# A two-layer decoder on one core: small matrix products moved beside the projections, the cosine product read from PSUM, and four array quarters for one apply

## The chip, the cores and the metric

The kernel runs on one core of one Trainium2 chip. The metric is the device time of one execution in microseconds (us), the median of several runs. TensorE (PE, its weight loads PEld) multiplies matrices into eight PSUM banks, VectorE (DVE), ScalarE (ACT) and GpSimd (POOL) do the rest, and SyncE (SP) issues the transfers. The engines run in order, each its own queue, and wait for one another on semaphores.

## The reference, cut to what matters

A pre-norm decoder of two layers over x of 32 x 56 x 128 and a context of 32 x 1500 x 128. Each layer is self-attention, cross-attention and a feed-forward part with routed experts. The change touches the cross-attentions:

```python
# layer 0: 16 heads of 64; the causal mask leaves the first 56 of the 1500 keys
scores = einsum('bthd,bshd->bhts', q, k) / 8 + causal
ctx = einsum('bhts,bshd->bthd', softmax(scores), v)
out = ctx @ Wo + bo
# layer 1: 16 heads of 8; q and k are rotated by position over all 1500 keys
q, k = q * cos + rotate_half(q) * sin, k * cos + rotate_half(k) * sin
attn = softmax(einsum('bhqd,bhkd->bhqk', q, k) / sqrt(8))
out = einsum('bhqk,bhkd->bqhd', attn, v) @ Wo.T
```

## The kernel before

There are six stages, one after the other, with some steps of a stage put into the loop of the one before it.

**Layer 0's cross-attention** (`l0_xattn`) walks over 16 tiles of two batch rows. In each round of its loop TensorE does the scores of tile t (line 626, 32 products of 56 x 56), turns the softmax of tile t-1 (636), projects queries (570), applies the softmax to the values of tile t-1 (650, 32 products of 64 x 64), projects keys (579), multiplies by Wo (660) and projects values (589). A product of the apply takes 56 rows of the array, in its upper or lower half (r), and 64 columns, left or right. Before the change both halves r are paired with column half r, so two of the array's four quarters work, and one PSUM bank (`C_BANK + g`) takes four of the eight head pairs. ScalarE copies each bank to `CT` (774) once its half of the apply is done. Values are projected to the same two banks.

**Layer 1's cross-attention** (`l1_xattn`) is a loop over 32 batch rows with 12 rounds each, one per 128 keys (`kt`). `order()` lists the steps, and every engine goes through that one list and does its part of each step. A round has the scores of this row's keys (2034, two banks), ScalarE's exponentials of the two banks (2206), and a peak step for a row ahead (2010): scores again, from which VectorE takes the maximum (2127, two banks of four that only the peaks use). In odd rounds two applies follow (2050, bank 3). In even rounds a projection for a later row follows: values (1996) in rounds 0, 2 and 4, keys (1987) in rounds 6, 8 and 10, each in one bank. `side(b)` hangs further steps on rounds. The small ones that use TensorE stand between the two applies of an odd round: `out` (1, every other row), `fold` (5), `finish` (7, every other row), `full` (9) and `turn` (11).

Scores, projections and small products share PSUM banks 0, 1 and 2 in turn: a ring counts on by two for a score and by one for the others (`at`). A step waits until the last reader of its bank is done (`free`): the exponential for a score, a copy or a sum for the others. So the place of a step in the list also sets which bank the steps behind it get.

A keys chunk goes on as follows: ScalarE copies it from PSUM to `T0` (2184), VectorE multiplies `T0` by the cosine (2120, step `blend`, one round later), GpSimd multiplies by the sine (2255) and adds (2261), ScalarE casts the sum to bf16 (2190, step `high`), and GpSimd makes the rest (2266). The bank is free after ScalarE's copy.

## Time and profile before

| | |
|---|---|
| median of 3 runs (lowest, highest) | 1411.46 us (1409.82, 1418.43) |
| the profiled execution's own time | 1422.09 us |
| its span, first to last instruction | 1420.3 us |
| busy in the span: PE, PEld | 1272.0 us (90%), 880.4 us (62%) |
| busy in the span: DVE, ACT, POOL | 1062.3, 800.7, 836.4 us (75%, 56%, 59%) |
| mean granted clock of TensorE | 0.946 of full speed |

Busy time counts an instruction from its start to its end. Matmuls overlap and their ends are modelled, so the start of one group of matmuls to the start of the next says more than busy time. The profiled execution is 0.75% above the median; its rows show where time goes, and a difference found in them is carried over to the median as it is.

### The profile page before, as it was taken

Reading aid. Unit: us, or ns where it says so; the run is one execution under the profiler, and the core shown is the slowest. Engines: PE = TensorE matmul, PEld = TensorE weight load, DVE = VectorE, ACT = ScalarE, POOL = GpSimd, SP = SyncE. Lnnn points to the kernel's source line nnn. Section 1 sums busy time; section 2 is a strip of 40 time slices with the busy share of each in tenths; the row PEclk is TensorE's granted clock in tenths of the full one; section 3 lists DMA queues with packets and bytes.
Section 4 is the critical chain, followed back from the end, with each engine's and each line's share of the span. In section 5 each row is a group of like instructions: output and inputs, shape, how many; then the busy total and the mean of one; then the engine's idle time right before and its main releaser. Section 6 shows DMA issues by size and latency. Waiting matters only on the chain.

```text
span 1420.3 us, 41872 instructions
## 1 busy us (share of the span) xinstructions
PE 1272.0 (90%) x17134; PEld 880.4 (62%) x17134; DVE 1062.3 (75%) x1817; ACT 800.7 (56%) x1760; POOL 836.4 (59%) x839
## 2 busy tenths in 40 slices
PE   6787999998697899668989999999999999878978
PEld 4556787768694666434556655665666656545956
DVE  6795676756476888686878888889889987853636
ACT  2441435336463334136768878888888877746531
POOL 6575232252366666467767877787778777652042
PEclk9887999999898899979999999999999999989999
DMA  5000800004421503374775666657566656442111
GB/s 137 1 2 25 282 3 2 6 28 139 134 60 32 84 1 77 89 165 106 145 148 142 112 146 141 137 117 153 135 129 124 152 124 110 100 144 75 44 43 45
DMA packets 84847, 136.15 MB, mean 96 GB/s; under 512 B 19809, under 2 KB 68322, under 8 KB 81314
## 3 DMA queue, kind: packets, MB, share of 16 engines
q1 hardware_dynamic: 80946, 125.87, 38.6%
q0 software_dynamic: 3712, 7.61, 1.9%
q8 instruction: 137, 2.24, 0.8%
q14 instruction: 52, 0.43, 0.1%
HBM read 98.38 MB, written 40.76 MB: 98 GB/s over the span
## 4 chain that ended last, share of the span: by engine, by line
PE 46%; DVE 4%; ACT 3%; issue 3%; another core or an unknown queue 1%; DMA 1%; POOL 1%; DVEq 0%; ACTq 0%; SPq 0%; POOLq 0%
PE ps L2050 12%; PE ps L2034 8%; PE ps L1987 7%; PE ps L1996 6%; PE ps L2010 5%; ACT ARENA L2206 2%; PE ps L2476 2%; PE ps L2512 2%; DVE ARENA L2127 2%; PE ps L2059 1%; PE ps L2523 1%; PE ps L2486 1%; PE ps L2019 1%; DMA ARENA<-key_parts 1%
## 5 line engine op out<-in xcount | busy, mean ns | idle before, releaser
L2127 DVE TENSOR_REDUCE ARENA<-ps 112x2 f32<-112x1000 f32 x384 | 454.7, 1195 | 96.4 <-PE ps L2010 88.3
L2206 ACT ACTIVATE ARENA<-ps 128x448 f32<-128x448 f32 (+1 forms) x768 | 376.5, 546 | 96.1 <-PE ps L2034 86.9
L2255 POOL TENSOR_TENSOR ARENA<-ARENA 64x500 f32<-64x500 f32 x192 | 219.6, 1144 | 35.1 <-ACT ARENA L2184 11.5
L2050 PE MATMUL ps<-ARENA 128*17 128x112 f32 x6144 | 215.9, 266 | 2.5 <-issue 2.5
L2034 PEld LDWEIGHTS ps<-ARENA 64*128 64x128 bf16 (+1 forms) x3072 | 88.5, 97 | 144.2 <-ACT ARENA L2206 83.3
L2034 PE MATMUL ps<-ARENA 64*128 64x112 bf16 (+1 forms) x3072 | 147.0, 215 | 26.9 <-ACT ARENA L2206 15.3
L2050 PEld LDWEIGHTS ps<-ARENA 128*17 128x17 f32 x6144 | 131.9, 98 | 62.6 <-issue 53.0
L2010 PE MATMUL ps<-ARENA 64*112 64x500 bf16 x768 | 153.4, 390 | 12.4 <-DVE ARENA L2127 8.9
L131 POOL TENSOR_TENSOR rs<-rs,mhalf 128x1 f32<-128x1 f32 x96 | 71.2, 743 | 126.6 <-DVE rs L126 126.3
L2261 POOL TENSOR_TENSOR ARENA<-ARENA 128x500 f32<-128x500 f32 x96 | 134.6, 1402 | 8.5 <-DVE ARENA L2120 1.1
L2266 POOL TENSOR_TENSOR ARENA<-ARENA 128x500 bf16<-128x500 f32 x96 | 103.8, 1093 | 42.5 <-ACT ARENA L2190 42.5
L1996 PE MATMUL ps<-ARENA 128*128 128x128 f32 (+1 forms) x768 | 112.4, 291 | 2.0 <-ACT ARENA L2206 1.5
L1996 PEld LDWEIGHTS ps<-ARENA 128*128 128x128 f32 (+1 forms) x768 | 95.1, 193 | 26.1 <-issue 20.5
L1987 PE MATMUL ps<-ARENA 128*128 128x500 f32 x192 | 108.8, 650 | 1.4 <-DVE ARENA L2101 0.9
L2120 DVE TENSOR_TENSOR ARENA<-ARENA 128x500 f32<-128x500 f32 x96 | 84.8, 884 | 0.0
L2184 ACT COPY ARENA<-ps 128x500 f32<-128x500 f32 x96 | 55.3, 577 | 49.9 <-PE ps L1987 41.0
L2197 ACT COPY ARENA<-ps 128x512 f32<-128x512 f32 x96 | 56.5, 588 | 33.1 <-PE ps L1996 32.6
L160 ACT COPY XT<-ps 128x128 f32<-128x128 f32 x96 | 25.6, 271 | 83.7 <-PE ps L155 82.8
L800 POOL TENSOR_TENSOR ARENA<-ARENA 128x896 f32<-128x896 f32 x16 | 27.0, 1690 | 77.6 <-DVE ARENA L729 77.6
L2190 ACT CAST ARENA<-ARENA 128x500 bf16<-128x500 f32 x96 | 59.6, 620 | 15.2 <-POOL ARENA L2261 13.4
L2010 PEld LDWEIGHTS ps<-ARENA 64*112 64x112 bf16 x768 | 53.4, 131 | 21.4 <-DVE ARENA L2127 16.1
L1276 ACT ACTIVATE ARENA<-ps,ARENA 128x128 f32<-128x128 f32 x168 | 48.0, 372 | 33.1 <-PE ps L986 25.5
(331 smaller groups left out, 2364.3 us busy)
## 6 DMA issues: line engine op xcount, KB each, us to landing
ARENA<-key_parts SPq DMA_DIRECT2D x192, 187.5 KB, 5.0
ARENA<-in_ctxT SPq DMA_DIRECT2D x96, 250.0 KB, 3.3
key_parts<-ARENA SPq DMA_DIRECT2D x64, 375.0 KB, 3.9
slots<-in_c_blank SPq DMA_DIRECT2D x2, 1472.0 KB, 12.9
results<-ARENA SPq DMA_DIRECT2D x42, 64.0 KB
last_slots<-in_c_blank SPq DMA_DIRECT2D x1, 2144.0 KB, 12.8
ARENA<-in_L_ffn_W SPq DMA_DIRECT2D x1, 2048.0 KB, 8.7
ARENA<-in_L_ffn_W SPq DMA_DIRECT2D x4, 512.0 KB, 9.9
```

Source lines behind the costliest of these rows:

```text
L131: e.tensor_tensor(rs[:, t:t + 1], rs[:, t:t + 1], mhalf[:, 0:1], ALU.pow).then_inc(ln(INV, k, t)[0], 1)
L1987: e.matmul(ps[:, b1, 0:500], wk, C[b % 3][:, 500 * ch:500 * ch + 500], start=True, stop=True) \
L1996: m = e.matmul(ps[0:ROWS[kt], b1, 128 * k:128 * k + 128], C[b % 3][:, KT * kt:KT * kt + ROWS[kt]], wv, start=True, stop=True)
L2010: m = e.matmul(ps[0:112, b1 + h, 0:500], Q0[r, b % 3, g].rearrange("p j s -> p (j s)"), KS[b % 4][r, g, 500 * ch:500 * ch + 500], start=Tr ...
L2034: m = e.matmul(ps[0:ROWS[kt], b1[h], 112 * g:112 * g + 112], KS[b % 4][r, g, KT * kt:KT * kt + ROWS[kt]], Q1[r, b % 2, 112 * g:112 * g + 112],
L2050: m = e.matmul(ps[32 * c:32 * c + 17, 3, 112 * u:112 * u + 112], V[b % 3][0:ROWS[kt], kt, x, :], Pb[0:ROWS[kt], n % NP_, 112 * x:112 * x + ...
L2120: e.tensor_tensor(T1[:, n % 3, :], T0[:, n % 2, :], cos[:, 500 * ch:500 * ch + 500], ALU.mult) \
L2127: e.tensor_reduce(mxp[0:112, b % 2, 2 * g:2 * g + 2, ch], ps[0:112, b1:b1 + 2, 0:500], AX, ALU.max) \
L2206: e.activation(Pb[0:ROWS[kt], n % NP_, 448 * h:448 * h + 448], ps[0:ROWS[kt], b1[h], 0:448], ACT.Exp, bias=0.0, scale=1.0).then_inc(exped. ...
L2255: e.tensor_tensor(T2[r:r + 64, :], T0[64 - r:128 - r, n % 2, :], sin[64 - r:128 - r, sl], ALU.mult) \
L2261: e.tensor_tensor(T1[:, n % 3, :], T1[:, n % 3, :], T2, ALU.add).then_inc(k_sum.sem, 1)
L2266: e.tensor_tensor(Kl[:, sl], T1[:, (3 * b + ch) % 3, :], Kh[:, sl], ALU.subtract).then_inc(k_lo.sem, 1)
```

## The change

Three things are changed.

1. In `l0_xattn` the apply pairs array half r with column half r for the tile's first batch row and with the other one for the second (`r ^ b`), so all four quarters are used in turn. A bank now takes all heads of one batch row. The scores go to bank `r ^ b` and the values are projected in the order that fits. The apply signals once per tile, after its last product, and ScalarE copies both banks after that.
2. In `l1_xattn` the small products move to even rounds, between the peak and the projection: `out` to round 0, `fold` to 4, `turn` to 6, `finish` to 8, `full` to 10. On VectorE their part stands ahead of the round's peak. None of these steps issues a transfer, and the lists of GpSimd and SyncE are the same instruction by instruction.
3. For rows from 2 on, VectorE's cosine product belongs to the step `keys`, one round earlier than before: it reads the projection from its PSUM bank, after ScalarE's copy and ahead of the odd round's peak, and the bank is free only when VectorE is done.

```diff
-            applied, c_cp = signal("applied", 32), signal("c_cp", 32)
+            applied, c_cp = signal("applied", 16), signal("c_cp", 32)
...
-                        m = e.matmul(ps[64 * r:64 * r + 56, V_BANK + b, :], ck[:, 2 * t + b, :], wr[:, r],
+                        m = e.matmul(ps[64 * r:64 * r + 56, V_BANK + b, :], ck[:, 2 * t + b, :], wr[:, r ^ b],
...
-                                m = e.matmul(ps[64 * b:64 * b + 56, r, 56 * c:56 * c + 56], qT[rows, i, c % 4, n:n + 56],
+                                m = e.matmul(ps[64 * b:64 * b + 56, r ^ b, 56 * c:56 * c + 56], qT[rows, i, c % 4, n:n + 56],
...
-                    for g in range(2):
-                        w.wait_ge(*free[C_BANK + g])
-                        w.wait_ge(*p_cp(2 * t + g + 1))
-                        for c in range(4 * g, 4 * g + 4):
-                            for b in range(2):
-                                for r in range(2):
-                                    n = 128 * (c % 4) + 64 * b
-                                    m = e.matmul(ps[64 * r:64 * r + 64, C_BANK + g, n:n + 64],
-                                                 V[64 * r:64 * r + 56, t % 2, b, 64 * c:64 * c + 64],
-                                                 PT[64 * r:64 * r + 56, c, 64 * b:64 * b + 64], start=True, stop=True)
-                        m.then_inc(applied.sem, 1)
-                        free[C_BANK + g] = c_cp(2 * t + g + 1)
+                    for b in range(2):
+                        w.wait_ge(*free[C_BANK + b])
+                    for c in range(8):
+                        w.wait_ge(*p_cp(2 * t + c // 4 + 1))
+                        for b in range(2):
+                            for r in range(2):
+                                o = 64 * (r ^ b)
+                                m = e.matmul(ps[o:o + 64, C_BANK + b, 64 * c:64 * c + 64],
+                                             V[64 * r:64 * r + 56, t % 2, b, 64 * c:64 * c + 64],
+                                             PT[64 * r:64 * r + 56, c, 64 * b:64 * b + 64], start=True, stop=True)
+                    m.then_inc(applied.sem, 1)
...
-                        w.wait_ge(*c_cp(2 * t + c // 4 + 1))
+                        w.wait_ge(*c_cp(2 * t + 2))
...
-                        for g in range(2):
+                        for b in range(2):
                             if t >= 2:
                                 w.wait_ge(*projected(t - 1))
-                            w.wait_ge(*applied(2 * t - 1 + g))
-                            e.copy(CT[:, 4 * g:4 * g + 4, :], ps[:, C_BANK + g, :].rearrange("p (c n) -> p c n", c=4)) \
+                            w.wait_ge(*applied(t))
+                            e.copy(CT[:, :, 64 * b:64 * b + 64], ps[:, C_BANK + b, :].rearrange("p (c n) -> p c n", c=8)) \
                                 .then_inc(c_cp.sem, 1)
...
-                    f[9].append(("full", b + 1))
+                    f[10].append(("full", b + 1))
...
-                    f[5].append(("fold", b - 1))
-                    f[11].append(("turn", b - 1))
+                    f[4].append(("fold", b - 1))
+                    f[6].append(("turn", b - 1))
...
-                    for kt, step in ((1, "out"), (3, "norm"), (6, "scale"), (7, "finish")):
+                    for kt, step in ((0, "out"), (3, "norm"), (6, "scale"), (8, "finish")):
...
-                    f[3].append(("query", 3))
+                    f[2].append(("query", 3))
...
+                    steps = side(b)[kt] if n < B * NK else []
+                    small = [x for x in steps if x[0] in ("full", "fold", "turn", "out", "finish", "query")]
+                    singles = [x for x in steps if x[0] in ("keys", "values")]
                     if n < B * NK:
                         yield ("score", b, kt)
+                        if engine == "dve":
+                            yield from small
...
+                        if engine != "dve":
+                            yield from small
-                    steps = side(b)[kt] if n < B * NK else []
-                    short = [x for x in steps if kt % 2 and x[0] in ("full", "fold", "turn", "out", "finish", "query")]
                     if n >= 3 and n % 2:
                         yield ("apply", *divmod(n - 3, NK))
-                        yield from short
                         yield ("apply", *divmod(n - 2, NK))
-                    singles = [x for x in steps if x[0] in ("keys", "values")]
                     yield from singles
-                    yield from [x for x in steps if x not in short and x not in singles]
+                    yield from [x for x in steps if x not in small and x not in singles]
...
-                    free[b1] = k_cp(3 * b + ch + 1)
+                    free[b1] = k_cos(3 * b + ch + 1) if b >= 2 else k_cp(3 * b + ch + 1)
...
-                elif kind in ("blend", "cosine"):
+                elif kind == "cosine" or kind == "keys" and b >= 2:
...
-                    e.tensor_tensor(T1[:, n % 3, :], T0[:, n % 2, :], cos[:, 500 * ch:500 * ch + 500], ALU.mult) \
-                        .then_inc(k_cos.sem, 1)
+                    src = T0[:, n % 2, :] if kind == "cosine" else ps[:, b1, 0:500]
+                    e.tensor_tensor(T1[:, n % 3, :], src, cos[:, 500 * ch:500 * ch + 500], ALU.mult).then_inc(k_cos.sem, 1)
```

In TensorE's list, batch row 12, rounds 9 to 11. Before: the apply of round 9 (2050) with `full` (2019) inside, round 10's score (2034), peak (2010) and keys projection (1987), and the score of round 11. The names in brackets are the semaphores waited for: `exped` is an exponential, `peaked` a maximum on VectorE, `q_full` VectorE's part of `full`.

```order
L2050 MATMUL ps<-ARENA 17x112 x8
L2019 MATMUL ps<-ARENA 128x112 [waits k_cp,shift_step]
L2019 MATMUL ps<-ARENA 128x112 x3
L2050 MATMUL ps<-ARENA 17x112 x8
L2034 MATMUL ps<-ARENA 128x112 [waits exped]
L2034 MATMUL ps<-ARENA 128x112 x7
L2010 MATMUL ps<-ARENA 112x500 [waits peaked]
L2010 MATMUL ps<-ARENA 112x500
L1987 MATMUL ps<-ARENA 128x500 [waits q_full]
L2034 MATMUL ps<-ARENA 92x112 [waits exped]
```

After, from `full` of round 10 on (2023 is `full`, 1991 keys, 2038 scores, 2014 peaks, 2054 applies; the score and peak of round 10 stand just ahead):

```order
L2023 MATMUL ps<-ARENA 128x112 [waits exped,shift_step]
L2023 MATMUL ps<-ARENA 128x112 x3
L1991 MATMUL ps<-ARENA 128x500 [waits exped]
L2038 MATMUL ps<-ARENA 92x112 [waits q_full,exped]
L2038 MATMUL ps<-ARENA 92x112 x7
L2014 MATMUL ps<-ARENA 112x500 [waits peaked]
L2014 MATMUL ps<-ARENA 112x500
L2054 MATMUL ps<-ARENA 17x112 x16
L2038 MATMUL ps<-ARENA 128x112 [waits exped,k_cos]
L2038 MATMUL ps<-ARENA 128x112 x7
```

`full` has left the odd round and stands ahead of the keys projection. The ring has moved on by one, so the projection gets the bank of its own round's first score and waits for the exponential of it (`exped`), where it waited for `q_full`. The next even round's score waits for `k_cos`.

On VectorE, the same rounds. Before: the peaks (2127) of rounds 8 and 9, `full` (2139), and the cosine products (2120) of rounds 8 and 10 behind the odd rounds' peaks.

```order
L2127 TENSOR_REDUCE ARENA<-ps 112x2 [waits peak_mm] x2
L2139 TENSOR_TENSOR ARENA<-ps,ARENA 128x448 [waits shift_t,masked,scored]
L2120 TENSOR_TENSOR ARENA<-ARENA 128x500 [waits k_cp,k_lo]
L2127 TENSOR_REDUCE ARENA<-ps 112x2 [waits peak_mm] x2
L2120 TENSOR_TENSOR ARENA<-ARENA 128x500 [waits k_cp,k_lo]
L2127 TENSOR_REDUCE ARENA<-ps 112x2 [waits peak_mm] x2
```

After (2131 peaks, 2125 cosine, 2143 `full`), from round 7 to the peak of round 11:

```order
L2131 TENSOR_REDUCE ARENA<-ps 112x2 [waits peak_mm] x2
L2125 TENSOR_TENSOR ARENA<-ps,ARENA 128x500 [waits k_cp,k_lo]
L2131 TENSOR_REDUCE ARENA<-ps 112x2 [waits peak_mm]
L2143 TENSOR_TENSOR ARENA<-ps,ARENA 128x448 [waits shift_t,masked,scored]
L2131 TENSOR_REDUCE ARENA<-ps 112x2 [waits peak_mm]
L2125 TENSOR_TENSOR ARENA<-ps,ARENA 128x500 [waits k_cp,k_lo]
L2131 TENSOR_REDUCE ARENA<-ps 112x2 [waits peak_mm]
```

The cosine product now stands between the even and the odd peak, with PSUM (`ps`) as a source, and `full` ahead of round 10's peak.

## Rows read from the trace of the kernel before

**Rows 1.** Two stretches: busy us and instructions of each engine, granted clock, DMA.

```profile
core 0: us, PE busy (x) PEld busy (x) DVE busy (x) ACT busy (x) POOL busy (x), PEclk, DMA share, GB/s
142.00:250.00 108.00, 107.51 (x1628) 85.00 (x1626) 77.90 (x111) 46.20 (x75) 32.26 (x25) 1.00 0.29 94
745.00:1171.00 426.00, 419.80 (x7392) 258.92 (x7392) 376.79 (x475) 348.38 (x765) 332.32 (x305) 1.00 0.62 134
```

**Rows 2.** The same for the apply line L650 alone, first stretch.

```profile
142.00:250.00 108.00, 18.73 (x576) 17.52 (x576) 1.00 0.29 94
```

**Rows 3.** One tile of the cross-attention in time order: start, us, engine, line.

```profile
215.60 1.05 PE L626 MATMUL ps<-ARENA 64*56 64x56 f32 x64
...
219.12 2.08 PE L650 MATMUL ps<-ARENA 56*64 56x64 f32 x64
...
221.13 1.78 PE L579 MATMUL ps<-ARENA 128*128 128x224 f32 x8
...
221.24 0.59 ACT L774 COPY ARENA<-ps 128x512 f32<-128x512 f32 x1 [0.29 <-PE ps L650]
```

**Rows 4.** Starts of TensorE's score groups, batch 11 round 1 to batch 12 round 3.

```profile
870.64 0.37 PE L2034 MATMUL ps<-ARENA 64*128 64x112 bf16 x8
...
872.59 0.37 PE L2034 MATMUL ps<-ARENA 64*128 64x112 bf16 x8
...
874.19 0.37 PE L2034 MATMUL ps<-ARENA 64*128 64x112 bf16 x8
...
875.60 0.37 PE L2034 MATMUL ps<-ARENA 64*128 64x112 bf16 x8
...
877.20 0.37 PE L2034 MATMUL ps<-ARENA 64*128 64x112 bf16 x8
...
879.29 0.37 PE L2034 MATMUL ps<-ARENA 64*128 64x112 bf16 x8
...
880.87 0.37 PE L2034 MATMUL ps<-ARENA 64*128 64x112 bf16 x8
...
882.67 0.37 PE L2034 MATMUL ps<-ARENA 64*128 64x112 bf16 x8
...
884.25 0.37 PE L2034 MATMUL ps<-ARENA 64*128 64x112 bf16 x8
...
886.09 0.37 PE L2034 MATMUL ps<-ARENA 64*128 64x112 bf16 x8
...
887.70 0.40 PE L2034 MATMUL ps<-ARENA 64*92 64x112 bf16 x8
...
889.48 0.37 PE L2034 MATMUL ps<-ARENA 64*128 64x112 bf16 x8
...
892.49 0.37 PE L2034 MATMUL ps<-ARENA 64*128 64x112 bf16 x8
...
894.42 0.28 PE L2034 MATMUL ps<-ARENA 64*128 64x112 bf16 x4 [0.26 <-ACT ARENA L2206]
```

**Rows 5.** One keys round (batch 12, round 6) in time order, all engines.

```profile
899.52 0.37 PE L2034 MATMUL ps<-ARENA 64*128 64x112 bf16 x8
...
899.98 0.98 ACT L2206 ACTIVATE ARENA<-ps 128x448 f32<-128x448 f32 x2 [0.48 <-PE ps L2034]
...
900.03 1.10 PE L1987 MATMUL ps<-ARENA 128*128 128x500 f32 x2
...
901.08 0.24 PEld L2034 LDWEIGHTS ps<-ARENA 64*128 64x128 bf16 x8 [0.75 <-ACT ARENA L2206]
...
901.25 0.58 ACT L2184 COPY ARENA<-ps 128x500 f32<-128x500 f32 x1 [0.29 <-PE ps L1987]
```

**Rows 6.** ScalarE's cast of a keys chunk, one round earlier.

```profile
898.88 0.62 ACT L2190 CAST ARENA<-ARENA 128x500 bf16<-128x500 f32 x1
```

**Rows 7.** Two VectorE lines: ns min/median/max, first and last start, forms.

```profile
L2120 DVE TENSOR_TENSOR ARENA<-ARENA x62: 662/670/1527, 746.9 to 1167.3; 128x500 f32<-128x500 f32 x62
...
L690 DVE TENSOR_TENSOR ARENA<-ps,ARENA x32: 1027/1092/1094, 124.8 to 298.8; 128x896 f32<-128x896 f32 x32
```

**Rows 8.** Waits of TensorE's weight loads ahead of line L2059: us, times, longest.

```profile
PEld ps L2059 <- issue: 3.5, 19, 0.2
```

More of the change, by code:

```diff
@@ L642, in apply @@
                     w.wait_ge(*v_cp(2 * t + 2))
-                    for g in range(2):
-                        w.wait_ge(*free[C_BANK + g])
-                        w.wait_ge(*p_cp(2 * t + g + 1))
-                        for c in range(4 * g, 4 * g + 4):
-                            for b in range(2):
-                                for r in range(2):
-                                    n = 128 * (c % 4) + 64 * b
-                                    m = e.matmul(ps[64 * r:64 * r + 64, C_BANK + g, n:n + 64],
-                                                 V[64 * r:64 * r + 56, t % 2, b, 64 * c:64 * c + 64],
-                                                 PT[64 * r:64 * r + 56, c, 64 * b:64 * b + 64], start=True, stop=True)
-                        m.then_inc(applied.sem, 1)
-                        free[C_BANK + g] = c_cp(2 * t + g + 1)
+                    for b in range(2):
[10 more added lines that the diff above has]
+                    for b in range(2):
+                        free[C_BANK + b] = c_cp(2 * t + b + 1)
                 def project(t):
@@ L743, in act_values @@
                 if t >= 2:
-                    w.wait_ge(*applied(2 * t - 2))
+                    w.wait_ge(*applied(t - 1))
                 for b in range(2):
@@ L759, in act @@
                             if t >= 2:
-                                w.wait_ge(*applied(2 * t - 2))
+                                w.wait_ge(*applied(t - 1))
                             w.wait_ge(*turned(2 * t - 1 + g))
@@ L769, in act @@
                     if 1 <= t <= NT:
-                        for g in range(2):
+                        for b in range(2):
                             if t >= 2:
                                 w.wait_ge(*projected(t - 1))
-                            w.wait_ge(*applied(2 * t - 1 + g))
-                            e.copy(CT[:, 4 * g:4 * g + 4, :], ps[:, C_BANK + g, :].rearrange("p (c n) -> p c n", c=4)) \
+                            w.wait_ge(*applied(t))
+                            e.copy(CT[:, :, 64 * b:64 * b + 64], ps[:, C_BANK + b, :].rearrange("p (c n) -> p c n", c=8)) \
                                 .then_inc(c_cp.sem, 1)
@@ L1787, in side, with order @@
                 return f
-            def order():
+            def order(engine=None):
                 yield from (("clear", 0), ("mask", 0), ("mask", 1), ("keys", 2, 0), ("keys", 2, 1))
@@ L2167, in dve @@
                 w.wait_ge(*c1_in(len(loads)))
-                for step in order():
+                for step in order("dve"):
                     dve_step(e, w, step)
```

## The prediction

> **What bounds the kernel now.** I read three things: the busy time of two long stretches, then the order of events inside one tile of layer 0's cross-attention, then the starts of TensorE's score groups in layer 1's. The reader is to see in the first that TensorE is busy throughout: 107.5 of 108 us in the one stretch and 419.8 of 426 in the other, at the full granted clock, while VectorE has 377 of those 426 us, ScalarE 348 and GpSimd 332 [rows 1]. So both places run at TensorE's pace or at that of a loop TensorE stands in, and the rest of the span is not touched by the change.
>
> Layer 1 is so regular that single rounds can be read off as differences of score starts [rows 4]. Batch 11, rounds 1 to 11: 1.95 (out), 1.60, 1.41, 1.60, 2.09 (fold), 1.58, 1.80 (finish), 1.58, 1.84 (full), 1.61, 1.78 (turn). A plain odd round is 1.41, and a small product in one adds 0.54 (out), 0.68 (fold), 0.39 (finish), 0.43 (full) or 0.37 (turn). An even round with its projection is 1.58 to 1.61. Batch 12 has no `out` in round 1: rounds 0 and 1 are 3.01 together and round 2 is 1.93, 0.33 more than in batch 11, because ScalarE's copy of the finished sums (step `own`, round 1) then gets in front of the exponentials; with `out` in round 1 that copy had cover. Odd batches so take 18.84 + 1.60 = 20.44 us, even ones 3.01 + 1.93 + the nine other rounds 1.41 + 1.60 + 2.09 + 1.58 + 1.41 + 1.58 + 1.84 + 1.61 + 1.78 = 19.84. Some 22 of the 32 batches (4 to 25) look like this.
>
> What makes an even round 1.6 is seen in one of them [rows 5]. With the score at T = 899.52, the exponentials start at T + 0.46 and the two take 0.98; the projection starts at T + 0.51; the next score's weight load, released by the exponentials, comes 0.12 after they end, and the score itself at T + 1.59, 1.08 after the projection's start. So the projection and the exponentials of the same round run side by side and end almost together.
>
> **Layer 0, the apply.** The 64 matmuls of one apply take 2.08 us, the 64 of the scores 1.05 [rows 3]. The scores use four quarters of the array, the apply two; with two quarters 32 matmuls each run through a quarter in 2.08, with four 16 each in 1.05, so in both a quarter gives one matmul per 65 ns. The new apply has four quarters with 16 each: 1.05, a gain of 1.0 a tile. Nine applies (576 matmuls) stand in the stretch in which TensorE never rests [rows 1, 2]. ScalarE's copies now start only after the whole apply and take two times 0.59 plus about 0.1 at the front, 1.3; the keys projection beside it holds TensorE for some 1.6 of its 1.78 [rows 3], so the cover is 0.3, and without it the product with Wo would wait. I take 9 x 1.0 for these nine. The other seven stand among the first steps of the next stage, or (the last two) have no keys projection as cover; bounds are 0 and 7 x 1.0, I take 2. Layer 0: **-11**, between -4 and -16.
>
> A place where the Trainium skill speaks against this part: "TensorEngine Tiling (Array Packing)", Gotcha 1: PSUM Pressure, says that different row tiles cannot access the same PSUM bank at the same time. The trace does not bear it out for this kernel, since the old apply did just that. The row: both halves r write bank `C_BANK + g`, and its 64 matmuls take 2.08 us, while 500 columns of the same type take 1.10 / 2 = 0.55 each [rows 3, 5]; 64 columns in proportion are 70 ns, and 64 of them one after another would be 4.5. It is a rival below.
>
> **Layer 1, the small products.** In an even round the ring gives the score two banks, the small product the third and the projection the first of the score's two again. The projection then waits for this round's first exponential. That one starts at T + 0.46, ends at the earliest at half of 0.98, and TensorE goes on 0.12 later: T + 1.07. With 1.08 from there to the next score the round takes **2.15** instead of 1.59, whatever the small product costs by itself: fold, the longest, starts at T + 0.51 and without the gaps at its sides (below) takes some 0.3 to 0.5, so it is done by about then. The next score needs the second exponential and the small product's reader, both done by then. The old odd rounds all become 1.41.
>
> New even batch: 1.60, 1.41, 1.93, 1.41, 2.15 (fold), 1.41, 2.15 (turn), 1.41, 1.58, 1.41, 2.15 (full), 1.41 = 20.02, +0.18. New odd batch: round 0 (out) and round 8 (finish) are 2.15 too, and round 2 is 1.93 since `own` has lost its cover: 21.14, +0.70. Mean **+0.44** a batch.
>
> The moved steps run past nothing else that counts. They issue no DMA, GpSimd's and SyncE's lists are the same, and on ScalarE the copies of `turn` and `finish` come behind the exponentials as before. On VectorE the small part waits ahead of the even peak: its longest, `full` or `fold`, ends near T + 1.9, and peaks have two bank pairs, so TensorE's next peak but one (at T + 3.8) finds its bank free. I cost that at nothing.
>
> **The cast that loses its cover.** ScalarE casts a keys chunk after the exponentials of rounds 1, 5 and 11. In the fold round the cast ended at 899.50, 0.02 before the next score [rows 5, 6]. Without fold in that round the next score comes 0.68 earlier and ScalarE's own chain is no shorter, so the cast ends 0.66 after it and the exponentials start 0.2 later than T + 0.46; round 6, now bound by the first of them, grows by 0.2. Round 11 loses `turn` likewise, and round 0 grows by 0.1 to 0.2. Together +0.35, between 0 and 0.4.
>
> **The cosine product from PSUM.** No row shows this operation. Its nearest: 896 columns with one PSUM operand take 1092 ns, hardly varying, and 500 columns from SBUF 662 to 1527, median 670 [rows 7]. In proportion the first gives 0.61; I take 0.67, with 0.6 and 0.9 as ends. VectorE has time to spare, so a shorter product gives nothing. But the keys' bank now waits for it. ScalarE's copy starts at 901.25 and takes 0.58, to T + 2.31 [rows 5]; the product ends at T + 2.98, and 0.12 later is T + 3.10. The next even score, which needs that bank, would have come at 1.58 + 1.41 = T + 2.99. Three times 0.11 is **+0.33** a batch; the bounds are 0 (the odd round takes it up) and 3 x 0.3, if VectorE still has the even peak or, in round 10, `full` ahead of it.
>
> **Sum.** 0.44 + 0.35 + 0.33 = 1.12 a batch, over 22 batches 25 us. The ten others have waits of several us from other sources, and from batch 28 on there are no keys to project; I take +3 for them, between -5 and +10. Layer 1 is +28, layer 0 -11, together **+17**. The profiled execution's own 1422.1 (span 1420.3) would become 1439; the same +17 on the median of 1411.5 gives **1428**. A measurement of this kernel can tell about 1% from no change, 14 us.
>
> **Rivals.**
> *Faster: the drains are saved and the projection does not wait.* Between the applies each small product had a gap of 0.18 ahead of it (3.5 us in 19 for `fold` [rows 8]), and `fold` one of 0.2 behind. Beside the projection these go: 0.18 x 4 (three in every batch, two more in every other) + 0.2 = 0.92, less `own`'s 0.33 in every other batch, is 0.76; over 22 batches 17, and with layer 0 -28: 1383. This is what the skill's "TensorEngine Tiling", Key Properties, would have it do: a change of tiling mode drains TensorE. For it speak the gaps themselves; against it the first exponential, which cannot end before T + 0.95 [rows 5]. The point: if rounds with a small product come out at 2.0, layer 1 costs 11 and the whole is zero; below that the kernel is faster.
> *About the same:* cast and cosine find cover in odd rounds. 22 x 0.44 = 10, less 11: 1410.
> *Slower by more:* two halves of the array cannot write one bank together. The scores, which now mix banks, go from 1.05 to the old apply's 2.08, 16 tiles x 1.03 = +16, and the apply gains nothing: 1411.5 + 28 + 16 = 1455. The Trainium skill's rule above would give this; the old apply's pace speaks against it.
>
> **How the numbers follow.** The forecast (1416 to 1445 by the bounds above) 0.50; about the same (1397 to 1424) 0.25; faster 0.20; slower by more 0.05. The range 1388 to 1450 leaves out most of the faster case and the last. Faster by over 1% (below 1397) 0.20; within 1% 0.27, which is the second case and a little of the first; slower by over 1% (above 1426) 0.53.
>
> **What would show it.** Score starts in batches 4 to 25: plain odd rounds 1.41, even ones with a small product 2.15 with the projection released by ScalarE's exponential, round 2 at 1.93 in all batches, even scores after keys rounds released by VectorE's cosine product. The apply at 1.05 and the scores still at 1.05. I am wrong if the projections start 0.6 after the score, if the first exponential is done much earlier than half of the pair, or if layer 1's loop is held elsewhere by GpSimd's chain, which I read as having slack.

## The result, and the profile after

| | before | after |
|---|---|---|
| median of 10 runs each, one chip (lowest, highest) | 1412.37 us (1409.58, 1423.80) | 1429.81 us (1425.75, 1438.67) |
| ratio, 95% interval | | 1.0110 (1.0077 to 1.0143) |
| the profiled execution's own time, span | 1422.09, 1420.3 us | 1437.22, 1435.4 us |
| first score of layer 1's loop, from the span's start | 622.9 us | 618.1 us |
| first to last score of that loop | 683.6 us | 703.0 us |
| last score to the end | 113.8 us | 114.3 us |

The changed kernel is 1.1% slower by the ratio, and the medians are 17.4 us apart. Between the two profiled executions the 15.1 us part into -4.8 up to layer 1's first score, +19.4 inside layer 1's loop and +0.5 behind it. The three rows at the bottom are read from the start of the first and of the last single score product (2038 after, 2034 before).

**Layer 1.** The windows view of batches 4 to 25, before the change and after it (busy us of each engine, then granted clock, DMA share, GB/s):

```profile
726.30:1174.40 448.10, 441.50 (x7761) 271.97 (x7759) 395.48 (x495) 365.84 (x803) 346.30 (x317) 1.00 0.62 135
...
719.20:1185.60 466.40, 432.30 (x7759) 273.93 (x7755) 384.40 (x497) 363.33 (x803) 320.81 (x318) 1.00 0.60 130
```

The same 22 batches took 448.1 us before. TensorE was busy for 98.5% of that stretch, and now is for 432.3 / 466.4 = 92.7%, at the same clock. Its work has not grown: it now rests. What it rests for is in the waits of TensorE and of its weight loads in these stretches (us, times, longest), two lines of before (scores 2034, exponentials 2206) and three of after:

```profile
PE ps L2034 <- ACT ARENA L2206: 2.7, 11, 0.3
...
PEld ps L2034 <- ACT ARENA L2206: 63.3, 130, 0.7
...
PE ps L1991 <- ACT ARENA L2210: 20.0, 55, 0.6
...
PEld ps L2038 <- ACT ARENA L2210: 58.4, 88, 0.7
...
PEld ps L2038 <- DVE ARENA L2125: 23.7, 65, 0.7
```

The wait of the scores' weight loads for the exponentials (63.3, now 58.4) was there before. The first and third lines of after have no counterpart before: keys projections (1991) that wait for ScalarE's exponential (2210), and scores (2038) that wait for VectorE's cosine product (2125). One keys round of batch 12, round 6, shows both (start, us, engine, line; it answers to [rows 5, 6]):

```profile
898.77 0.37 PE L2038 MATMUL ps<-ARENA 64*128 64x112 bf16 x8
898.81 0.62 ACT L2194 CAST ARENA<-ARENA 128x500 bf16<-128x500 f32 x1
...
899.19 0.21 PE L2069 MATMUL ps<-ident,ARENA 56*128 56x56 f32 x1
899.31 1.00 ACT L2210 ACTIVATE ARENA<-ps 128x448 f32<-128x448 f32 x2
...
900.02 1.08 PE L1991 MATMUL ps<-ARENA 128*128 128x500 f32 x2 [0.61 <-ACT ARENA L2210]
...
901.03 0.37 PE L2038 MATMUL ps<-ARENA 64*128 64x112 bf16 x8
...
901.21 0.58 ACT L2188 COPY ARENA<-ps 128x500 f32<-128x500 f32 x1 [0.80 <-PE ps L1991]
...
901.89 0.68 DVE L2125 TENSOR_TENSOR ARENA<-ps,ARENA 128x500 f32<-128x500 f32 x1 [1.22 <-ACT ARENA L2188]
...
902.62 0.21 PEld L2038 LDWEIGHTS ps<-ARENA 64*128 64x128 bf16 x8 [0.37 <-DVE ARENA L2125]
```

The small product `turn` (2069) is done 0.63 after the score, and then TensorE waits 0.61 for the first exponential: the projection starts at T + 1.25 instead of T + 0.51, and runs alone instead of beside the exponentials. The round takes 2.26. The cast (2194) ends 0.66 after the score and the exponentials start at T + 0.54. The next round would be 1.41, but the score at its end waits for the cosine product, which itself waited for ScalarE's copy (2188), not for VectorE: 1.59.

**Layer 0.** One tile in which nothing is late (it answers to [rows 3]):

```profile
212.24 1.05 PE L626 MATMUL ps<-ARENA 64*56 64x56 f32 x64
...
215.76 1.16 PE L650 MATMUL ps<-ARENA 56*64 56x64 f32 x64
216.85 1.78 PE L579 MATMUL ps<-ARENA 128*128 128x224 f32 x8
218.47 1.95 PE L661 MATMUL ps<-ARENA 128*128 128x128 f32 x16
```

The apply (650) takes 1.16, the scores (626) still 1.05. From score to score such a tile takes 10.60, before 11.52. Another tile, in the same loop:

```profile
159.59 0.23 DVE L1233 CAST ARENA<-ARENA 128x128 bf16<-128x128 f32 x1 [3.80 <-DMA ARENA<-in_c_count]
...
160.45 1.16 PE L650 MATMUL ps<-ARENA 56*64 56x64 f32 x64
160.85 1.09 DVE L721 TENSOR_TENSOR ARENA<-ps,ARENA 128x896 f32<-128x896 f32 x1
...
161.98 0.95 ACT L767 ACTIVATE ARENA<-ARENA 128x896 f32<-128x896 f32 x1 [2.30 <-DVE ARENA L721]
...
162.84 1.05 ACT L775 COPY ARENA<-ps 128x512 f32<-128x512 f32 x2
...
164.03 2.02 PE L661 MATMUL ps<-ARENA 128*128 128x128 f32 x16 [0.71 <-ACT ARENA L775]
```

Here VectorE is late: a step of the next stage in its list (1233) waits 3.80 for a transfer, where it waited 1.85 before. ScalarE's exponential (767) so starts late, the copies of the apply's banks (775) are queued behind it, and the product with Wo (661) waits for them. Wo starts 2.42 after the end of the apply here, 2.83 and 2.55 in two other tiles, where 1.55 is the rule, and those three tiles gain nothing. The second of them waits in the same way (step 1199, 2.15 for a transfer, before 0.17). In the third VectorE is not late: ScalarE's own step of the next stage (1290, 1.91) and two table loads of 1.28 stand ahead of its exponential.

### The profile page after: what moved, and what is told of

Same layout as the page of the kernel before. It is cut to its first block, busy times and chain, and to the rows that moved or that the text cites. A ratio compares the mean times of both kernels' runs of the same rounds, so it can differ in the third digit from the quotient of the medians.

```text
span 1435.4 us, 41853 instructions
## 1 busy us (share of the span) xinstructions
PE 1242.9 (87%) x17134; PEld 868.2 (60%) x17134; DVE 1053.8 (73%) x1817; ACT 795.6 (55%) x1760; POOL 798.0 (56%) x839
## 4 chain that ended last, share of the span: by engine, by line
PE 29%; ACT 16%; DVE 7%; issue 5%; POOL 1%; DMA 1%; another core or an unknown queue 1%; ACTq 0%; SPq 0%; DVEq 0%; POOLq 0%
ACT ARENA L2210 10%; PE ps L1991 6%; PE ps L2000 5%; PE ps L2038 4%; DVE ARENA L2125 3%; PE ps L2054 3%; ACT ARENA L2188 3%; PE ps L2516 2%; PE ps L2480 2%; DVE ARENA L2131 2%; PE ps L2014 2%; PE ps L2527 1%; ACT ARENA L2201 1%; PE ps L2063 1%; PE ps L2490 1%
## 5 line engine op out<-in xcount | busy, mean ns | idle before, releaser
L2259 POOL TENSOR_TENSOR ARENA<-ARENA 64x500 f32<-64x500 f32 x192 | 208.3, 1085 | 35.8 <-ACT ARENA L2188 12.3
L2054 PE MATMUL ps<-ARENA 128*17 128x112 f32 x6144 | 189.8, 263 | 2.2 <-issue 2.2
L2054 PEld LDWEIGHTS ps<-ARENA 128*17 128x17 f32 x6144 | 138.4, 98 | 46.3 <-issue 44.9
L1991 PE MATMUL ps<-ARENA 128*128 128x500 f32 x192 | 105.6, 633 | 27.9 <-ACT ARENA L2210 23.6
L2265 POOL TENSOR_TENSOR ARENA<-ARENA 128x500 f32<-128x500 f32 x96 | 120.7, 1258 | 7.5
L2125 DVE TENSOR_TENSOR ARENA<-ps,ARENA 128x500 f32<-128x500 f32 x90 | 61.0, 679 | 55.9 <-ACT ARENA L2188 55.9
```

What stands on the lines that cost most here:

```text
L1991: e.matmul(ps[:, b1, 0:500], wk, C[b % 3][:, 500 * ch:500 * ch + 500], start=True, stop=True) \
L2054: m = e.matmul(ps[32 * c:32 * c + 17, 3, 112 * u:112 * u + 112], V[b % 3][0:ROWS[kt], kt, x, :], Pb[0:ROWS[kt], n % NP_, 112 * x:112 * x + ...
L2125: e.tensor_tensor(T1[:, n % 3, :], src, cos[:, 500 * ch:500 * ch + 500], ALU.mult).then_inc(k_cos.sem, 1)
L2259: e.tensor_tensor(T2[r:r + 64, :], T0[64 - r:128 - r, n % 2, :], sin[64 - r:128 - r, sl], ALU.mult) \
L2265: e.tensor_tensor(T1[:, n % 3, :], T1[:, n % 3, :], T2, ALU.add).then_inc(k_sum.sem, 1)
```

## The experiments

Each ratio is to runs of the kernel before on the same chip, with its 95% interval. It is taken over the single runs and differs by up to 0.3% from the quotient of the two medians beside it (two_moved: 0.9901). "Loop" is the time from the first to the last score of layer 1 in the profiled execution (before 683.6, after 703.0). l0_only and l0_copies run layer 1 as before, and their loops are 681.7 and 678.7, so a difference of some 5 us says nothing by itself. The rounds are differences of score starts; the odd batch is that of batches 11, 13 and 15 with the smallest sum:

| kernel | even batch 12, rounds 0 to 11 | sum | odd batch, rounds 0 to 11 | sum | loop |
|---|---|---|---|---|---|
| before | 1.61 1.41 1.93 1.41 1.60 2.09 1.59 1.41 1.59 1.84 1.61 1.77 | 19.85 | 1.61 1.95 1.61 1.41 1.60 2.09 1.59 1.79 1.59 1.84 1.61 1.77 | 20.45 | 683.6 |
| after | 1.61 1.41 1.93 1.41 2.14 1.41 2.25 1.60 1.59 1.56 2.10 1.60 | 20.61 | 2.15 1.41 1.93 1.41 2.15 1.41 2.25 1.60 2.10 1.60 2.10 1.60 | 21.70 | 703.0 |
| small_only | 1.71 1.41 2.05 1.41 2.15 1.41 2.25 1.41 1.59 1.41 2.10 1.43 | 20.32 | 2.27 1.41 2.62 1.41 2.15 1.41 2.25 1.41 2.10 1.41 2.10 1.43 | 21.97 | 710.1 |
| cos_only | 1.61 1.41 1.93 1.41 1.60 2.09 1.59 1.56 1.59 2.45 1.78 2.30 | 21.32 | 1.60 1.95 1.61 1.41 1.60 2.09 1.59 2.73 1.59 2.45 1.78 2.31 | 22.69 | 720.8 |
| second_bank | 1.60 1.41 1.93 1.41 2.58 1.41 2.69 1.60 1.59 1.56 2.53 1.60 | 21.91 | 2.59 1.41 1.93 1.41 2.58 1.41 2.69 1.60 2.53 1.60 2.53 1.60 | 23.87 | 746.0 |
| after_peak | 1.61 1.41 1.93 1.41 1.96 1.41 1.71 1.60 1.59 1.56 2.38 1.64 | 20.21 | 2.37 1.41 1.93 1.41 1.96 1.46 1.71 1.60 2.55 1.60 2.38 1.64 | 22.02 | 696.8 |
| after_place | 1.71 1.47 1.76 1.41 2.15 1.57 2.16 1.41 1.59 1.41 2.60 1.43 | 20.67 | 2.15 1.41 1.93 1.41 2.15 1.41 2.25 1.41 2.10 1.41 2.10 1.43 | 21.16 | 691.5 |
| l0_peak | 1.61 1.41 2.16 1.41 1.96 1.41 1.71 1.49 1.59 1.41 1.75 1.66 | 19.55 | 1.83 1.58 2.90 1.41 1.96 1.46 1.71 1.48 1.62 1.80 1.75 1.66 | 21.16 | 681.1 |
| two_moved | 1.71 1.41 1.82 1.41 1.96 1.41 1.71 1.49 1.59 1.84 1.61 1.43 | 19.38 | 1.71 1.96 1.62 1.41 1.96 1.47 1.71 1.87 1.59 1.84 1.61 1.43 | 20.16 | 671.1 |

### The three parts, each alone

**l0_only**: the kernel before with the changed `l0_xattn`, and nothing else of the change.

> The layer 0 part alone, layer 1 as before. Theory (the three parts add up; the trace of the changed kernel has layer 0's sixteen score starts over 173.6 us where there were 178.2): about 5 us less, 1407 (1402 to 1411), the apply at 1.16 us instead of 2.08 and the scores still at 1.05, layer 1's rounds as before. Rival (the loss sits in layer 0, its scores slowed by mixing banks): 1420 or more.

Measured: 1417.08 against 1424.40 us, ratio 0.9961 (0.9931 to 0.9992). Layer 1's first score comes at 617.3, 5.6 earlier than before, and a free tile takes 10.60. So layer 0's part is a gain, of about 5 us (1 to 10 by the interval) and not 11.

**small_only**: the kernel before with the small products in even rounds, the cosine product where it was.

```diff
-                    f[5].append(("fold", b - 1))
-                    f[11].append(("turn", b - 1))
+                    f[4].append(("fold", b - 1))
+                    f[6].append(("turn", b - 1))
```

> The moved small products alone; layer 0 and the cosine product as before. Theory (the projection waits for the exponential of its own round's first score bank): rounds with a small product 2.10 to 2.25, all odd rounds 1.41, an even batch 20.1 and an odd one 21.1 us against 19.85 and 20.45, +0.45 a batch on average, in all +10 to +14 us: 1424. Rival (saved drains of TensorE decide): 0.76 less a batch, 1395.

Measured: 1448.55 against 1424.40 us, ratio 1.0166 (1.0102 to 1.0229), loop +26.5. Rounds 4, 6, 8 and 10 came out as in the changed kernel, 2.10 to 2.25, without any hold by the cosine product: the wait for the exponential belongs to this part. The expectation missed rounds 0 and 2, which grew to 2.27 and 2.62. Batch 11, round 2 in time order:

```profile
878.03 1.25 POOL L2264 TENSOR_TENSOR ARENA<-ARENA 128x500 f32<-128x500 f32 x1
878.56 0.21 PEld L2037 LDWEIGHTS ps<-ARENA 64*128 64x128 bf16 x8 [0.18 <-issue]
...
879.31 0.61 ACT L2193 CAST ARENA<-ARENA 128x500 bf16<-128x500 f32 x1 [0.58 <-POOL ARENA L2264]
...
879.83 0.34 ACT L2221 COPY ARENA<-ps 128x224 f32<-128x224 f32 x1
880.06 0.98 ACT L2209 ACTIVATE ARENA<-ps 128x448 f32<-128x448 f32 x2
```

ScalarE, with the score's banks ready, stands in the cast (2193), which waits for GpSimd's sum (2264) until 879.28; the exponentials start 1.49 after the score. GpSimd's chain for a batch's last keys chunk begins with a cosine product that stands behind the peak of round 11, and starts only when round 0 has begun (897.19, the score at 896.85), while rounds 11 and 1 have become shorter. In the changed kernel that product starts in round 11 (908.74, its score at 907.87), and round 2 is 1.93.

**cos_only**: the kernel before with the early cosine product from PSUM and the longer hold of the bank.

```diff
-                    free[b1] = k_cp(3 * b + ch + 1)
+                    free[b1] = k_cos(3 * b + ch + 1) if b >= 2 else k_cp(3 * b + ch + 1)
...
-                elif kind in ("blend", "cosine"):
+                elif kind == "cosine" or kind == "keys" and b >= 2:
...
+                    src = T0[:, n % 2, :] if kind == "cosine" else ps[:, b1, 0:500]
```

> The cosine product from PSUM one round earlier alone, with the bank held until VectorE is done; small products and layer 0 as before. Theory (the hold is only felt where the odd round behind the keys projection is a plain one): three of six such odd rounds in two batches were 1.78 to 1.84 and cover it; only round 7 of even batches grows, 1.41 to 1.60: +0.1 a batch, +2 us, 1414. Rival 1 (the hold costs 0.19 behind every keys projection, as in the changed kernel): +0.57 a batch, +12 us, 1425. Rival 2 (VectorE's shorter product, 0.68 instead of 0.88 us, is worth its time): 96 x 0.2 = 19 us less.

Measured: 1470.15 against 1424.40 us, ratio 1.0318 (1.0256 to 1.0381), loop +37.2. The expectation fell. Rounds 7, 9 and 11, those with a small product behind a keys round, went from 1.79, 1.84 and 1.77 to 2.73, 2.45 and 2.31. Round 9 of batch 12:

```profile
923.24 0.58 ACT L2184 COPY ARENA<-ps 128x500 f32<-128x500 f32 x1 [0.29 <-PE ps L1987]
...
923.92 0.68 DVE L2121 TENSOR_TENSOR ARENA<-ps,ARENA 128x500 f32<-128x500 f32 x1 [0.18 <-ACT ARENA L2184]
...
924.75 0.36 PE L2019 MATMUL ps<-ARENA 112*128 112x112 bf16 x4 [0.56 <-DVE ARENA L2121]
```

With the small products in odd rounds, the ring gives `full` (2019) the bank of the keys projection just made, so it waits in the middle of the round for ScalarE's copy and VectorE's product. The hold costs 0.15 to 0.19 a round when a whole odd round lies before the bank's next user, and 0.5 to 0.9 when that user is half a round away. So each of layer 1's two parts alone costs more (26.5 and 37.2) than both together (19.4): moving the small products takes away what waits for the hold, and the early cosine product takes away what makes ScalarE wait for GpSimd.

### What the small rounds wait for

**second_bank**: the changed kernel, with the ring skipping one bank behind a small product, so that the projection gets the score's second bank.

```diff
+                    if len(banks) == 3 and step[0] in ("full", "fold", "turn", "out", "finish"):
+                        ring += 1
```

> The changed kernel, but in rounds with a small product the projection takes the second bank of the round's own score instead of the first; the work is the same. Theory (the bank wait makes these rounds): the second exponential ends some 0.44 us after the first, so these rounds go from 2.10-2.25 to about 2.55-2.7, four a batch: 1.8 a batch, +40 us or more on the changed kernel, 1470. Rival (the small products' own time or TensorE's drains make them): rounds unchanged, 1430.

Measured: 1477.68 against 1424.40 us, ratio 1.0370 (1.0275 to 1.0464, two runs). Every round with a small product grew, by 0.43 or 0.44, about what the pair's second exponential takes (0.45: 1.00 for two, 0.55 for one); no other round changed. Round 6 of batch 12:

```profile
918.35 1.00 ACT L2212 ACTIVATE ARENA<-ps 128x448 f32<-128x448 f32 x2
...
919.49 1.08 PE L1993 MATMUL ps<-ARENA 128*128 128x500 f32 x2 [1.05 <-ACT ARENA L2212]
```

The projection starts 0.14 after the pair of exponentials has ended, where it started in the middle of the pair. This settles what the round waits for: the bank, and nothing in the small product.

**after_peak**: the changed kernel, with the small products in the banks of the peaks, so that the ring no longer moves on by one. VectorE takes its part behind the round's peak.

```diff
+                elif step[0] in ("full", "fold", "turn", "out", "finish") and len(banks) == 3:
+                    at[step] = 4 + 2 * (pair % 2)
+                    pair += 1
...
-                for step in order("dve"):
+                for step in order():
```

> The changed kernel with the small products in one bank of the peaks' pairs instead of the ring of three, and their part on VectorE behind the even peak; nothing else. Theory (the projection waits only because the ring gives it the score's first bank): the projection again starts some 0.5 us plus the small product after the score, rounds with a small product fall from 2.10-2.25 to 1.7-1.95, 1.1 a batch; layer 1 from 703 to about 680 us, ratio to before 0.995. Rival (taking a peak bank makes the next peaks wait for VectorE): no gain, 1.011.

Measured: 1430.47 against 1412.32 us, ratio 1.0107 (1.0069 to 1.0144). The rounds with `fold` and `turn` fell from 2.15 and 2.25 to 1.96 and 1.71, but those with `full`, `out` and `finish` rose to 2.38, 2.37 and 2.55. Round 10:

```profile
901.24 0.68 DVE L2128 TENSOR_TENSOR ARENA<-ps,ARENA 128x500 f32<-128x500 f32 x1 [0.17 <-ACT ARENA L2191]
...
901.84 2.30 DVE L2134 TENSOR_REDUCE ARENA<-ps 112x2 f32<-112x1000 f32 x2
...
903.17 0.36 PE L2026 MATMUL ps<-ARENA 112*128 112x112 bf16 x4 [0.61 <-DVE ARENA L2134]
```

`full` (2026) now needs the bank of the odd round's peak, and that maximum (2134) stands on VectorE behind the early cosine product (2128). The wait has moved from ScalarE to VectorE.

### What the cosine product's place costs

**after_place**: the changed kernel, with the early cosine product reading ScalarE's copy `T0`, and the bank free after that copy.

```diff
-                    free[b1] = k_cos(3 * b + ch + 1) if b >= 2 else k_cp(3 * b + ch + 1)
+                    free[b1] = k_cp(3 * b + ch + 1)
...
-                    src = T0[:, n % 2, :] if kind == "cosine" else ps[:, b1, 0:500]
+                    src = T0[:, n % 2, :]
```

> The changed kernel, but the early cosine product reads ScalarE's copy in SBUF and the bank is free after that copy; order and place unchanged. Theory (the bank's hold until VectorE is done is what makes the odd rounds behind a keys projection 1.56 to 1.60): those are 1.41 again, rounds 0 and 2 stay at 1.60 or 2.15 and 1.93, 0.5 a batch, layer 1 from 703 to about 692, ratio to before 1.003. Rival (VectorE's place ahead of the odd peak does it): rounds unchanged, 1.011; or more, if VectorE and GpSimd now meet at SBUF again.

Measured: 1426.17 against 1412.32 us, ratio 1.0104 (1.0060 to 1.0149). The odd rounds behind keys rounds fell from 1.56 to 1.60 back to 1.41 to 1.43, so the hold is what made them longer. The round of `full` grew to 2.60 from 2.10 in most even batches, which takes a part of it back. The loop of the profiled execution was 691.5, 11.5 shorter than with the change, but only 6.1 of that are in batches 4 to 25 (460.4 for 466.4), and this execution was the fastest of four. The ratio does not tell the two kernels apart: the intervals leave room for several us either way. That the hold makes these rounds longer is shown, a gain in the kernel's time is not.

### Layer 0's missing part, and a better kernel

**l0_copies**: l0_only, with ScalarE's two copies of the apply ahead of the exponential.

> The layer 0 part alone, with ScalarE's two copies of the applied sums put ahead of its exponential of the next tile. Theory (in tiles 2, 3 and 8 and in the last ones VectorE is late with extra steps, the exponential waits for it, the copies queue behind the exponential and the product with Wo waits 0.7 to 1.1 us): those waits go, tiles 2 to 10 all take 10.6 us, score starts over some 169 us instead of 173; 3 to 4 us less than the layer 0 part alone, ratio to before 0.993. Rival (VectorE sets these tiles, and a later exponential only delays it): same as the layer 0 part alone or slower, 0.997.

Measured: 1413.43 against 1412.32 us, ratio 1.0015 (0.9984 to 1.0046), no gain over l0_only's 0.9961. Wo's wait went in one of the three late tiles (1.55 after the apply again, in tile 8), but stayed in the other two (2.34 and 2.86), where TensorE then waited for VectorE itself (line 691). There VectorE still waits for the two transfers, 4.1 (1233) and 2.2 (1199). A free tile took 10.77 instead of 10.60, and the last six tiles took 70.0 from their first score to their last where l0_only has 64.0. Being queued behind the exponential was the cause in one tile of three; in the others it is VectorE's lateness, by whichever engine it reaches TensorE. A kernel in which these transfers come earlier was not run.

**best**: l0_copies with the edits of after_peak and after_place in layer 1.

> All three corrections together: layer 0 with the copies first, small products in the peaks' banks, early cosine product from SBUF with the bank freed by ScalarE. If the theories add up: even batches 19.1, odd ones 19.5 us against 19.85 and 20.45, layer 1 some 664 us instead of 684, layer 0 some 9 us less, ratio to before 0.980 (0.975 to 0.987). If VectorE, then some 92% busy in layer 1, becomes the bound, 0.990.

Measured: 1446.75 against 1412.32 us, ratio 1.0233 (1.0200 to 1.0267). It failed: the loop is 709.3, `full` has 3.17 and 3.44, `out` 2.59, `finish` 2.66. The two corrections meet at VectorE, where the peak whose bank `full` needs stands behind the cosine product. In round 9 of batch 12 that product, read from SBUF, takes 1.31 us; from PSUM it had taken 0.68:

```profile
911.42 1.31 DVE L2128 TENSOR_TENSOR ARENA<-ARENA 128x500 f32<-128x500 f32 x1
912.66 2.29 DVE L2134 TENSOR_REDUCE ARENA<-ps 112x2 f32<-112x1000 f32 x2
...
913.99 0.36 PE L2026 MATMUL ps<-ARENA 112*128 112x112 bf16 x4 [1.40 <-DVE ARENA L2134]
```

**l0_peak**: l0_only, with all small products in even rounds and in the peaks' banks, the cosine product in its old place.

> Layer 0's part, the small products in even rounds in the peaks' banks, but the cosine product back in its old place behind the odd peak and from SBUF. Theory (a small product in a peak's bank waits for the odd peak on VectorE, and that one is late only where the cosine product stands ahead of it): full, out and finish rounds, 2.38, 2.37 and 2.55 with the early cosine, fall to 1.8 to 2.1; fold and turn stay at 1.96 and 1.71; rounds 0 and 2 grow, since the sum comes later and the cast behind it holds ScalarE. Layer 1 some 680 us, ratio to before 0.994. Rival (the peak banks themselves are too few): full, out and finish rounds stay above 2.3, ratio 1.01.

Measured: 1415.83 against 1416.67 us, ratio 0.9994 (0.9970 to 1.0019). `full`, `out` and `finish` have 1.75, 1.83 and 1.62 here, and in best, without the hold and from SBUF, they stayed long; so it was the early cosine product's place ahead of the peaks that had made them 2.4 and more. What is gained in the small rounds is lost in round 2 of odd batches, 2.90: as in small_only, ScalarE's cast waits for GpSimd's sum (1.03 in batch 13), and the exponentials start 1.78 after the score.

**two_moved**: l0_only, with only `fold` and `turn` moved (rounds 4 and 6), in the peaks' banks. `out`, `finish` and `full` stay in their odd rounds, the cosine product stays too.

```diff
-                    f[5].append(("fold", b - 1))
-                    f[11].append(("turn", b - 1))
+                    f[4].append(("fold", b - 1))
+                    f[6].append(("turn", b - 1))
...
+                    moved = [x for x in steps if x[0] in ("fold", "turn")]
+                    yield from moved
...
+                elif step[0] in ("fold", "turn") and len(banks) == 3:
+                    at[step] = 4 + 2 * (pair % 2)
+                    pair += 1
```

> Layer 0's part; of the small products only fold and turn move (to rounds 4 and 6, in the peaks' banks), the others and the cosine product stay as before the change. Theory: rounds 4 and 5 together 1.96 + 1.41 = 3.37 instead of 3.69, round 6 1.71 to 1.76 instead of 1.59, round 11 1.41 instead of 1.77, some 0.1 back in round 0 through the cast: 0.4 less a batch, layer 1 some 10 us less, with layer 0's 5 ratio to before 0.990. Rival (what is won in odd rounds comes back as waits for ScalarE's exponentials and casts): layer 1 as before, ratio 0.996.

Measured: 1402.59 against 1416.67 us, ratio 0.9873 (0.9841 to 0.9904), the fastest of all. The loop is 671.1, 10.6 shorter than l0_only's 681.7 and 7.6 shorter than l0_copies' 678.7, the shortest with layer 1 as before. Round 6 of batch 12:

```profile
888.33 0.37 PE L2040 MATMUL ps<-ARENA 64*128 64x112 bf16 x8
...
888.80 0.26 PE L2071 MATMUL ps<-ident,ARENA 56*128 56x56 f32 x1
888.87 1.00 ACT L2212 ACTIVATE ARENA<-ps 128x448 f32<-128x448 f32 x2
889.00 1.11 PE L1993 MATMUL ps<-ARENA 128*128 128x500 f32 x2
```

The projection starts at T + 0.67 and runs beside the exponentials, with `turn` (2071) ahead of it at a cost of 0.12 to the round (1.71 for 1.59), where `turn` in round 11 cost 1.77 - 1.43 = 0.34. So the idea of the change holds for the two steps whose banks nobody late has to free.

## Why the prediction was right or wrong

The forecast was 1428 and the median came out at 1429.81. Its two terms, -11 and +28, were both too large in size, by 6 and by 9 us by the profiled executions, and these errors partly cancel. That the sum came within 2 us of the median is in part luck.

**What bounds, and the rounds with a small product: shown.** The wait of the projection for the first exponential was forecast at 2.15 a round; the rounds measured 2.10 to 2.25, and second_bank moved them by 0.43 or 0.44, about the second exponential. Round 2 at 1.93 in all batches, and plain odd rounds of 1.41 where no keys round is ahead, came as forecast. The faster rival needed the projection not to wait; its point of decision was 2.0 (17 us over 4 rounds in 22 batches make 1.96), and the rounds lie above it. The Trainium skill's rule behind it ("TensorEngine Tiling (Array Packing)", Key Properties: a change of tiling mode drains the array) agrees with the trace as far as the gaps go: `fold` had 0.18 ahead of it and 0.20 behind, in its new place it has the 0.22 that stood ahead of the projection, and an odd round without a small product is 1.41 again. The even rounds' wait for the bank took back more than those gaps.

**The cast: sized wrong.** The step said that round 6, round 0 and `turn`'s loss of cover in round 11 cost 0.35 together. Round 6 grew by 0.10 over the other small rounds, round 0 by nothing. In round 0 the step failed since the cast has cover again: round 11 is made 0.19 longer by the cosine hold, so the next score starts later and the exponentials begin 0.47 after it as before. In after_place, without the hold, round 11 is 1.43 and round 0 is 1.71. I had priced the two as if each stood alone. GpSimd's chain, which I read as having slack, has it only with the early cosine product: in small_only it held rounds 0 and 2.

**The cosine product from PSUM: duration right, hold too small.** 90 products took 667 to 680 ns, median 679, where I took 0.67. The hold came out at 0.15 to 0.19 a keys round, 0.53 to 0.57 a batch, against 0.33. Two steps of the sum failed. The handover on VectorE was not in it: the copy ends at 901.79, the product starts at 901.89, 0.10 later; 0.06 of that came back, as the score follows the product by 0.06 and not 0.12. And where a small product stands ahead of the projection, the next score comes 1.01 to 1.04 after the projection's start and not 1.08, so the bank is asked for that much sooner.

**Layer 1's sum.** A typical even batch went from 19.85 to 20.61, an odd one from 20.45 to 21.70: +1.0 a batch against the forecast's 1.12, so 22 for 22 batches. The trace has +18.3 for these batches (448.1 to 466.4). The rest is in rounds that were longer than typical: 22 batches of 20.15 on average make 443.3, so there were 4.8 of such stalls before, and by the same count (22 x 21.155 = 465.4) 1.0 after. The forecast took them as staying. The ten other batches gave +1.1 (19.4 less 18.3) where I had +3.

**Layer 0: sized wrong.** The forecast was 9 x 1.0 + 2. A free tile gained 0.92, as the apply takes 1.16 and not 1.05. The step that failed is the cover of ScalarE's copies: I had read it from one tile in which nothing is late, and so took that the nine in the busy stretch are all like it. In three of them, two with VectorE behind a transfer and one with ScalarE behind its own steps, Wo waits for the copies, and they gave nothing (0.03, 0.43 and 0.16 longer, from score to score). The eight tiles that gained gave 7.2 together. Between the last two scores 15.04 us pass for 13.00, a loss of 2.04 where the forecast's bounds for the last tiles began at 0. Most of it belongs to this one execution: 13.59 to 13.69 pass there in l0_only, l0_peak, two_moved and after_place, whose layer 0 is the same (more on it below).

**The rival of shared banks fell.** The scores, with both row halves in each bank in turn, stayed at 1.05, and the apply went to 1.16 with both halves r still writing the same bank. By the Trainium skill's rule ("TensorEngine Tiling (Array Packing)", Gotcha 1: PSUM Pressure: different row tiles cannot access the same bank simultaneously) neither would have been so short if it made them take turns; this trace does not agree with it for products of this size.

**My expectations in the experiments** came near for l0_only, second_bank and two_moved. Those for small_only, cos_only, after_peak and best failed for one reason: I added up corrections, each measured with everything else in place. cos_only, after_peak and best show that the price of a hold depends on how far away the next user of that bank is in every engine's list.

## What to carry to other kernels

Where projections and scores share a ring of banks, a step that is moved also shifts which bank every later step gets, so ask for each step behind it whose reader frees its bank, and when. Before a bank is held for a second reader, find its next user in the list: half a round away it cost 0.5 to 0.9, a whole round away 0.15 to 0.19. Price two edits that meet on one queue together: here each of layer 1's two parts was worse alone than both, and two corrections that each shortened the loop (to 696.8 and 691.5) made it longer together (709.3).

## What the runs showed of the hardware that was not expected

In layer 0's last tiles the granted clock falls to 0.50, the 1.2 GHz level, before the change and after it, where the products with Wo run. Before (Wo is line 660) and after (661), 589 being the next tile's values:

```profile
309.89 3.64 PE L660 MATMUL ps<-ARENA 128*128 128x128 f32 x16 [0.37 <-ACT ARENA L774]
313.46 1.93 PE L589 MATMUL ps<-ARENA 128*56 128x512 f32 x8
...
310.00:313.40 3.40, 3.40 (x16) 3.24 (x16) 0.00 (x0) 0.24 (x1) 1.98 (x2) 0.50 0.06 19
```

```profile
303.66 3.75 PE L661 MATMUL ps<-ARENA 128*128 128x128 f32 x16 [1.31 <-ACT ARENA L775]
...
307.34 3.06 PE L589 MATMUL ps<-ARENA 128*56 128x512 f32 x8
...
303.00:307.40 4.40, 3.74 (x18) 3.54 (x20) 0.00 (x0) 0.52 (x2) 1.95 (x2) 0.50 0.05 15
307.40:310.90 3.50, 3.50 (x12) 0.91 (x11) 0.92 (x4) 1.03 (x2) 0.76 (x2) 0.68 0.00 0
```

The 16 products with Wo take 3.64 and 3.75 there and 1.95 in the free tile above, so their slowness is not new. Ahead of the fall TensorE was busy for 5.18 of 7 us before (303 to 310), and for 1.18 of 3 us after (300 to 303). What is new is a longer wait ahead of Wo (1.31 for 0.37) and values that still run at the low level (3.06 for 1.93): 0.94 and 1.13 of this tile's loss of 2.04. The second of these is in this execution alone: in l0_only, l0_peak, two_moved and after_place, with the same layer 0, the wait is 1.31 too, but the values take 1.93, and the tile loses 0.6 to 0.7. Why the low level lasted longer here is open.

Three applies stretch to 2.5 to 3.5 us, before (2.75 to 3.68) as after, at a granted clock of 1.00. TensorE's weight loads have gaps of about 0.5 us "<-issue" there, beside GpSimd's indirect transfers:

```profile
274.42 0.97 POOL L1322 DMA_INDIRECT slots<-ARENA,IDX  x1 [0.30 <-issue]
...
275.67 0.24 PEld L650 LDWEIGHTS ps<-ARENA 56*64 56x64 f32 x5 [0.52 <-issue]
275.69 0.96 POOL L1322 DMA_INDIRECT slots<-ARENA,IDX  x1 [0.30 <-issue]
```

Four array quarters instead of two gave these applies nothing; what the gaps wait for was not tried.
